# A new order of engine work in a six-layer local-attention kernel, with rotary tables scaled in halves and two scalars read from columns

### Which function is being tuned?

```python
def attn_layer(x, Wqkv, qs, ksc, Wo):
    q, k, v = jnp.split(x @ Wqkv, 3, -1)              # 16 heads of 64
    q = l2norm(q) * qs                                # l2norm: t / max(norm, 1e-12)
    k = l2norm(k) * ksc
    q = q * cos * scale + rotate_half(q) * sin * scale
    k = k * cos * inv + rotate_half(k) * sin * inv
    out = local_attention(q, k, v)                    # window 32, softmax over 64 keys
    return out @ Wo
def ffn_layer(x, g, bln, W1, b1, W2, b2):
    xn = (x - mu) / jnp.sqrt(var + 1e-05) * g + bln
    a, gate = jnp.split(xn @ W1 + b1, 2, -1)
    return a * jax.nn.gelu(gate, approximate=False) @ W2 + b2
for i in range(6):
    x = attn_layer(shift_tokens(x), ...) + x
    x = ffn_layer(shift_tokens(x), ...) + x
```

### Which lines change?

TensorE's list stays in its order, with the projections' waits on fewer of them. ScalarE rounds the next layer's weights after the second copy of the probabilities, not before it, and copies the attention's output ahead of the carried keys. GpSimd scales the rotary table of the next layer in two halves, in two different tiles, each between the two halves' additions of q. VectorE takes the sums of the squares ahead of the inverse sums, an inverse-norm step ahead of the output, the rest of x ahead of the last inverse-norm step, and the variance ahead of the second row maximum. The guard of the norms and the rounding of x read a scalar from a column of SBUF.

```diff
-SPLIT_STEP = {FIRST_TILE[L] - 5 + j: (L, j) for L in range(1, LAYERS) for j in range(PARTS)}
+SPLIT_STEP = {FIRST_TILE[L] + j: (L, j) for L in range(1, LAYERS) for j in range(PARTS)}
...
+            pool.memset(guard[:, :], NORM_GUARD).then_inc(cleared, 1)
...
-            def tables(L):
+            def tables(L, h):
 
                 after(pool, rotated, 4 * (LAST_TILE[L - 2] + 1) if L > 1 else 0)
-                pool.tensor_tensor(tabl[L % 2][:, :, :], tab[:, :, :], scl[:, L:L + 1, :].broadcast_to([P, NT, 4 * DH]), ALU.mult).then_inc(tabs_ready, 1)
+                r = slice(2 * h, 2 * h + 2)
+                pool.tensor_tensor(tabl[L % 2][:, r, :], tab[:, r, :], scl[:, L:L + 1, :].broadcast_to([P, 2, 4 * DH]), ALU.mult).then_inc(tabs_ready, 1)
...
             def weights(g):
-
-                if live(g + 1) and g == FIRST_TILE[TILES[g + 1][0]] and TILES[g][0] + 1 < LAYERS:
-                    tables(TILES[g][0] + 1)
-                if g - 1 in SPLIT_STEP:
-                    weights_low(*SPLIT_STEP[g - 1])
-
-            for g in range(-1, G + 1):
-                if live(g + 1):
-                    add_halves(g + 1, 0, 0)
+                if g in SPLIT_STEP:
+                    weights_low(*SPLIT_STEP[g])
+
+            def table_half(g):
+                if g in SPLIT_STEP and SPLIT_STEP[g][1] < 2:
+                    tables(*SPLIT_STEP[g])
+
+            for g in range(-4, G + 1):
+                if live(g + 4):
+                    table_half(g + 4)
+                if live(g + 1):
                     add_halves(g + 1, 0, 1)
                 if live(g - 1):
                     ffn_inv_deviation(g - 1)
...
                     unit(g + 1, 1)
-                weights(g)
+                if live(g + 4):
+                    weights(g + 4)
+                if live(g + 2):
+                    add_halves(g + 2, 0, 0)
...
             def evac_k(g, b, a):
-                act.wait_ge(k_trans, 2 * g + b + 1)
-                act.wait_ge(k_carried, g + 1)
+                if a == 0:
+                    act.wait_ge(k_trans, 2 * g + b + 1)
+                if a == 0 and b == 0:
+                    act.wait_ge(k_carried, g + 1)
...
-            for g in range(-3, G):
+            for g in range(-5, G):
+                if live(g):
+                    ffn_scale(g)
...
-                weights(g)
                 if live(g + 1):
                     evac_p(g + 1, 1)
+                if live(g + 5):
+                    weights(g + 5)
+                if live(g + 1):
+                    evac_o(g + 1, 0)
                 if live(g + 2):
                     carry_k(g + 2)
-                if live(g + 1):
-                    evac_o(g + 1, 0)
...
                     ffn_square(g + 1)
-                    ffn_scale(g + 1)
...
             def project(g, c):
 
-                pe.wait_ge(xs_low, g + 1)
-                pe.wait_ge(w_low, PARTS * TILES[g][0] + 1 + c // 2)
+                if c == 0:
+                    pe.wait_ge(xs_low, g + 1)
...
+                if c % 2 == 0:
+                    pe.wait_ge(w_low, PARTS * TILES[g][0] + 1 + c // 2)
...
             for g in range(-3, G):
+                if live(g + 2):
+                    project(g + 2, 1)
                 if live(g + 1):
                     transpose_q(g + 1, 0)
...
                     transpose_o(g + 1, 1)
-                if live(g + 3):
-                    project(g + 3, 1)
...
-                v.tensor_scalar(xs[:, g % 2, 0, :], shifted_tokens(xT, t), 1.0, 1.0, ALU.mult, ALU.mult).then_inc(xs_high, 1)
+                v.tensor_scalar(xs[:, g % 2, 0, :], shifted_tokens(xT, t), cst[:, C_ONE:C_ONE + 1], 1.0, ALU.mult, ALU.mult).then_inc(xs_high, 1)
...
-                v.wait_ge(tabs_ready, L + 1)
+                v.wait_ge(tabs_ready, 2 * L + 1 + t // 2)
...
             def guard_sums(g):
                 v.wait_ge(sq_summed, g + 1)
-                v.tensor_scalar(ss[:, :], ss[:, :], NORM_GUARD, None, ALU.max).then_inc(ss_guarded, 1)
+                v.tensor_scalar(ss[:, :], ss[:, :], guard[:, :], 1.0, ALU.max, ALU.mult).then_inc(ss_guarded, 1)
...
                 if live(g):
                     row_sums(g)
-                    inv_sums(g)
                 if live(g + 1):
                     square_sums(g + 1)
                 if live(g - 1):
                     ffn_gated(g - 1, 0)
                 if live(g + 1):
                     guard_sums(g + 1)
+                if live(g):
+                    inv_sums(g)
                 if live(g - 1):
                     ffn_gated(g - 1, 1)
                 if live(g + 1):
                     inv_norms(g + 1, 0)
                 if live(g - 1):
                     ffn_gated(g - 1, 2)
+                if live(g + 1):
+                    inv_norms(g + 1, 1)
                 if live(g):
                     output(g, 0)
                 if live(g + 1):
-                    inv_norms(g + 1, 1)
                     inv_norms(g + 1, 2)
                     inv_norms(g + 1, 3)
...
                     inv_norms(g + 1, 6)
+                if live(g + 2):
+                    rest_of_x(g + 2)
+                if live(g + 1):
                     inv_norms(g + 1, 7)
-                if live(g + 2):
-                    rest_of_x(g + 2)
                 if live(g):
                     output(g, 1)
...
                 if live(g + 1):
                     row_max(g + 1, 0)
+                if live(g):
+                    ffn_variances(g)
+                if live(g + 1):
                     row_max(g + 1, 1)
-                if live(g):
-                    ffn_variances(g)
-                if live(g + 1):
                     shift_by_max(g + 1)
```

More of the change, by code:

```diff
@@ L150, in program @@
         fxn, fsq, fdiag = (sb(n, [P, P]) for n in ("fxn", "fsq", "fdiag"))
-        fvar, frs, exponent = (sb(n, [P, 1]) for n in ("fvar", "frs", "exponent"))
+        fvar, frs, exponent, guard = (sb(n, [P, 1]) for n in ("fvar", "frs", "exponent", "guard"))
         yout = sb("yout", [P, OUT_TILES, D])
@@ L320, in _ @@
                 move_v(g)
-                if g - 2 in SPLIT_STEP and SPLIT_STEP[g - 2][0] + 1 < LAYERS:
-                    split, j = SPLIT_STEP[g - 2]
+                if g + 2 in SPLIT_STEP and SPLIT_STEP[g + 2][0] + 1 < LAYERS:
+                    split, j = SPLIT_STEP[g + 2]
                     load_wqkv(split + 1, j)
@@ L398, in _ @@
             pool.wait_ge(in_tab, 16)
-            tables(0)
+            for h in range(2):
+                tables(0, h)
             pool.wait_ge(k_unit, GROUPS)
@@ L480, in _ @@
             act.wait_ge(x3h_trans, 1)
-            act.wait_ge(cleared, 5)
+            act.wait_ge(cleared, 6)
             for half in range(2):
@@ L880, in _ @@
             pe.wait_ge(f_bias, 2)
-            pe.wait_ge(cleared, 5)
+            pe.wait_ge(cleared, 6)
             for g in range(-3, G):
+                if live(g + 2):
+                    project(g + 2, 1)
                 if live(g + 1):
@@ L1218, in _ @@
             v.wait_ge(x_edge, 1)
-            v.wait_ge(cleared, 5)
+            v.wait_ge(cleared, 6)
             for g in range(-2, G + 1):
@@ L1250, in _ @@
                     inv_norms(g + 1, 6)
-                    inv_norms(g + 1, 7)
                 if live(g + 2):
                     rest_of_x(g + 2)
+                if live(g + 1):
+                    inv_norms(g + 1, 7)
                 if live(g):
@@ L1263, in _ @@
                     row_max(g + 1, 0)
-                    row_max(g + 1, 1)
                 if live(g):
@@ L1267, in _ @@
                 if live(g + 1):
+                    row_max(g + 1, 1)
                     shift_by_max(g + 1)
```

### Where does the old version spend its time?

One profiled execution on the slowest core, in us unless ns is written; L12 is line 12 of the kernel. 1 busy time (PEld: TensorE's weight loads), 2 busy tenths in 40 slices (PEclk: granted clock), 3 DMA queues, 4 the chain that ended last, 5 costly groups with the idle time before them and its releaser, 6 DMA issues.

```text
span 506.7 us, 12194 instructions; the slowest of 8 cores (500.3 to 506.7 us)
## 1 busy us (share of the span) xinstructions
PE 422.7 (83%) x4595; PEld 336.9 (66%) x4595; DVE 381.4 (75%) x818; ACT 330.8 (65%) x595; POOL 318.9 (63%) x227
## 2 busy tenths in 40 slices
PE   2545943589899999899999899998999899999784
PEld 2334832367677778677787777786777687787573
DVE  4489964767878878878878778879789788789432
ACT  2450012257778778778878778887788787787652
POOL 1065520668796677877877966977976977666300
PEclk9996755689999999999999999999999999999985
DMA  7960001735254234553353552444541641341300
GB/s 173 263 215 1 0 10 30 235 70 126 85 125 121 90 84 118 178 126 92 117 128 96 172 145 75 102 127 169 125 126 43 169 118 52 85 118 50 85 1 16
DMA packets 24777, 54.03 MB, mean 107 GB/s; under 512 B 2800, under 2 KB 6896, under 8 KB 24720
## 3 DMA queue, kind: packets, MB, share of 16 engines
q1 hardware_dynamic: 24720, 53.26, 38.6%
HBM read 42.43 MB, written 10.81 MB: 105 GB/s over the span
## 4 chain that ended last, share of the span: by engine, by line
PE 50%; POOL 19%; DVE 12%; issue 12%; ACT 3%; DMA 2%; SPq 1%; POOLq 0%; DVEq 0%
PE ps L716 11%; PE ps L711 9%; POOL u L362 6%; PE ps L762 6%; PE ps L824 6%; PE ps L804 6%; PE ps L861 4%; POOL u L375 4%; PE ps L870 3%; POOL wlo L348 2%; DMA tr<-in_x 2%; POOL frs L380 2%; POOL sq L368 2%; POOL fdiag L385 2%; PE ps L842 1%
## 5 line engine op out<-in xcount | busy, mean ns | idle before, releaser
L1106 DVE TENSOR_TENSOR tr<-ps,tabl 128x1024 f32<-128x1024 f32 x80 | 96.2, 1222 | 40.2 <-ACT sq L492 40.1
L375 POOL TENSOR_TENSOR u<-u,rn 128x1024 f32<-128x1024 f32 x40 | 75.3, 1904 | 67.9 <-DVE rn L952 67.9
L362 POOL TENSOR_TENSOR u<-tr 128x512 f32<-128x512 f32 x80 | 100.5, 1280 | 25.1 <-DVE tr L1106 25.1
L492 ACT ACTIVATE sq<-ps 128x512 f32<-128x512 f32 x80 | 48.0, 600 | 62.7 <-PE ps L711 61.8
L711 PE MATMUL ps<-whi,xs 128*128 128x512 f32 x240 | 78.4, 409 | 0.0
L711 PE MATMUL ps<-wlo,xs 128*128 128x512 f32 x120 | 57.3, 478 | 9.1 <-DVE xs L1095 7.7
L711 PEld LDWEIGHTS ps<-whi,xs 128*128 128x128 f32 x240 | 47.8, 199 | 6.9
L516 ACT ACT_TABLE_LOAD x40 | 51.3, 1283 | 0.7
L368 POOL TENSOR_TENSOR sq<-sq 128x1024 f32<-128x1024 f32 x20 | 47.5, 2375 | 3.7 <-ACT sq L492 3.7
L512 ACT ACTIVATE kT<-ps 64x512 f32<-64x512 f32 x80 | 47.2, 590 | 2.2 <-PE ps L716 0.8
L348 POOL TENSOR_TENSOR wlo<-wraw,whi 128x1024 fp32r<-128x1024 f32 x18 | 42.8, 2384 | 5.4 <-DVE u L1030 5.4
(11 more groups left out here) (172 smaller groups left out, 861.6 us busy)
## 6 DMA issues: line engine op xcount, KB each, us to landing
vf<-v_scratch SPq DMA_DIRECT2D x80, 256.0 KB, 5.0
v_scratch<-vs SPq DMA_DIRECT2D x20, 512.0 KB, 2.6
wraw<-in_wqkv SPq DMA_DIRECT2D x18, 512.0 KB, 4.5
wo<-in_wo SPq DMA_DIRECT2D x6, 512.0 KB, 5.9
w<-in_w SPq DMA_DIRECT2D x6, 341.0 KB, 6.3
vf<-in_w SPq DMA_DIRECT2D x5, 341.0 KB, 9.9
w<-in_w SPq DMA_DIRECT2D x6, 192.0 KB, 6.6
tr<-in_x SPq DMA_DIRECT2D x3, 256.0 KB, 11.7
```

Of the source, the lines that this page charges most:

```text
L362: pool.tensor_tensor(uh[:, j, :, :, lo], th[:, j, :, 0, :, lo], th[:, j, :, 1, :, hi], ALU.add).then_inc(added, 1)
L375: pool.tensor_tensor(x, x, rn[:, g % 2, j * H:(j + 1) * H].unsqueeze(2).broadcast_to([P, H, DH]), ALU.mult).then_inc((q_normed, k_normed)[ ...
L492: act.activation(sq[:, c * 512:c * 512 + 512], ps[:, QK_BANK[c], :], ACT.Square).then_inc(squared, 1)
L1106: v.tensor_tensor(tr[:, c, :, :].rearrange("p s (h d) -> p s h d", d=DH), q, cs, ALU.mult).then_inc(rotated, 1)
```

### How fast was the old version?

| | |
|---|---|
| median of 3 runs | 508.33 us (507.85 to 543.08) |
| the profiled execution | 509.51 us, span 506.7 us on its slowest core |
| busy in the span | PE 83%, VectorE 75%, GpSimd 63%, ScalarE 65% |
| chain that ended last | PE 50%, GpSimd 19%, VectorE 12%, issue 12% |
| granted TensorE clock | 0.930 on the slowest core, nine tenths or more of full speed in the slices from about 115 us on, but for the last |
| largest waits of TensorE in the loop | for the diagonal 16.8 us, for the rounded x 7.7 us |

### Faster or slower?

The edit saved 1.0% of the run time.

The kernel after takes 502.17 us (median of 4 runs, 501.49 to 504.88) against 508.33 (507.85, 508.33 and 513.79): a ratio of 0.9896, 95% interval 0.9873 to 0.9919, so about 1% faster; the two medians alone lie 1.2% apart. Times and ratios in this document leave out executions in a slower state (543.08 us of the kernel before, 529.99 us of one experiment), in which, where the clocks are on record, the cores of one die showed a lower one than the others. The profiled execution took 502.67 us, the span of its slowest core is 500.9.

A forecast was written before the change was run, and what follows sets the result against it. The prediction took TensorE to set the pace in the steady part, standing still for little but GpSimd's diagonal. Its terms summed as 508.3 - 5 (halves) - 3 (guard) + 4 (earlier variance), about 504 us, range 495 to 511.

The forecast's parts named there:

- three terms: Table in halves -5 us, guard's scalar from a column -3 us, variance read before the second row maximum +4 us.
- The earlier variance: VectorE reads the variance before the second row maximum: exponential 0.35 us later, +0.2 us net per tile, +4 us.
- for little but: In a steady step TensorE stands still for little but the 0.42 us wait for GpSimd's diagonal before the spread matmul.
- The column scalar: VectorE's guard falls from 907 ns to perhaps 0.2 us; only 0.15 us per tile credited, -3 us.
- the 0.2 us expected: Duration forecast for VectorE's 32-column guard once it reads its scalar from a column, against 907 ns.
- stays slow: Guard not shortened, later exponential (0.35 us) and last norm step (0.28 us) reach TensorE in 20 tiles: 516 us.
- The halves: GpSimd's rotary table scaled in two halves: 7.5 us less waiting for the diagonal, less about 2.5 us, -5 us.
- The first took TensorE's longest wait for the diagonal: Five waits of about 1.9 us, one per later layer with a whole table, fall by 1.5 us each, 7.5 us.
- The second term: The table halves delay GpSimd's diagonal a little in ten other tiles, costing about 2.5 us.
- strongest way to the other side: Slow guard, later exponential and later last norm step reach TensorE in 20 tiles: +12.6 against -5, 516 us.

### Why was the prediction right in its sum and wrong in its terms?

The kernel was forecast at 504 us and took 502.2, within the range. That the sum came out is luck: of its three terms one was right in sign and too large, one was nothing, and one had the wrong sign, and the errors made up for one another. In what follows a step is the stretch of the loop from one tile's last score matmuls to the next tile's, 19 in all, and a plain step is one without table work that shows.

**The main cause of the 1% is two parts of 2 to 3 us each.** The first is the earlier read of the variance: alone in the kernel before it brought 508.3 to 505.6 us, and taken out of the kernel after it brought 502.2 to 504.2. The second is the table in halves: with the whole table put back the kernel after took 505.3 us. Nothing else of the change was shown to gain. The 19 steps add up: 368.0 us before, 4.1 less by the earlier variance, 1.5 more by the rest of the new order, 2.8 less by the halves, 362.6 after.

**The earlier variance was forecast to cost 4 us, as the exponential comes later, and gains 2.0 to 2.7.** The mechanism forecast is there: TensorE lost its wait of 0.42 us for the diagonal and got one of 0.41 for the exponential. The step that failed is the one that ended the account there, with TensorE standing still "for little but" the diagonal; its waits ahead of the output matmul, 4.9 us over 18 tiles, were put at nothing in this term. The diagonal is not GpSimd's last work in the step: behind it come the fold of the squares and two additions of k's halves, all earlier by about the same 0.32 us. VectorE's guard of the norms, the larger of each sum of squares and a small constant, did not finish while those additions ran: it ended 0.04 us behind an addition in 160 of 160 tiles of each kernel. Behind it in VectorE's list stand the gated products that the output matmul waits for. So an earlier variance frees the guard earlier. With this edit alone the guard ended 0.31 us earlier after the last score matmuls, the last gated product 0.31, the output matmul began 0.28 earlier, and plain steps went from 19.13 to 18.82 us. That the gain runs through the guard was shown by doing the guard as a reduction, which does not stand still (0.21 us in the midst of the additions): with it the kernel took 499.5 us with the variance first and 498.0 with the maximum first, the loops 358.2 and 358.4 us, no gain left in the loop.

The Trainium skill, on the page "SBUF — State Buffer", section "Who interferes with whom", says that VectorE in its two-port modes and GpSimd take a shared pair of ports for a whole instruction and that the other engine "fully blocks"; it lists tensor-scalar instructions among those that can, and the reduction as one that never does. The trace agrees with both: the tensor-scalar guard ends 0.04 us behind GpSimd's addition each time, the reduction takes 0.21 us beside it. That the ports are the reason is the page's account; no run here shows them.

**The column scalar was forecast to make the guard 0.7 us shorter and to bring 3 us; it brought none.** The step that failed took 907 ns for the cost of the instruction's form. Most of it was the time until GpSimd's addition was done. Put back to immediates, the guard took 796 ns as against 794 and the kernel 502.8 us as against 502.2. In the few tiles in which no addition ran beside it, it took 0.23 us with a column (five cores, in the kernel with the whole table put back) and 0.17 with an immediate (one core): the 0.2 us expected is the guard's cost without the standstill, and the column adds to it. The prediction's case of the guard that "stays slow" is what happened, only not with the 516 us that it gave, as the later exponential cost nothing on balance.

**The halves were forecast at 5 us and gave about 3.** The direction was right, both terms were not. The first took TensorE's longest wait for the diagonal, 1.9 us, for the wait of five tiles with a whole table, and let 1.5 of each go. That longest wait comes at 480 us, and the last of the tables starts at 395.7:

```profile
209.02 0.49 PE L842 MATMUL ps<-fdiag,cst 128*128 128x128 f32 x2 [1.68 <-POOL fdiag L385]
...
480.24 0.54 PE L842 MATMUL ps<-fdiag,cst 128*128 128x128 f32 x2 [1.92 <-POOL fdiag L385]
```

The five waits were 1.15 us once and 1.64 to 1.68 four times, against 0.41 to 0.43 in plain steps, and the whole table made its step in the kernel before 0.75 us longer than a plain one once, 1.30 once and 1.26 three times, 5.8 us in all and not 7.5. The second term put the halves at 2.5 us in ten other tiles; they show in seven steps. With the variance behind the second maximum, as in the kernel before, they made these longer by 0.38 us once, 0.56 three times and 0.36 three times, 3.1 us in all: 2.7 less than the whole table. With the variance first they cost 0.68 us once, 0.86 three times and 0.66 three times, 5.2 in all, and the whole table, put back, 1.02 us once and 1.76 to 1.80 four times, 8.1 in all on the cores with no stretch of lower clock: 2.9 less. In layers of three tiles every tile has a weight part ahead of the half, and the layer as a whole gets hardly shorter than with the whole table (58.10 against 58.34 us for three steps). Most of the gain is in the two layers of four tiles, 1.03 and 1.08 us: in the first neither half shows, in the second one half falls into a tile without a weight part and does not show.

**The two parts work side by side.** The earlier variance does nothing in a step where GpSimd is late already: the whole-table steps stayed at 20.38 us with it, and those with a half at 19.5 to 19.7 us with it or without. Only the plain steps get shorter by it, so a whole table costs 1.56 us over a plain step with it and 1.26 without. It gained 4.1 us of the loop where five steps have a whole table, and 3.4 where seven have a half that shows; the halves gain 2.7 us without it and 2.9 with it.

**What stays open.** With the variance and the whole table the same, the loop is 1.5 us longer with the rest of the reordering than without it (365.4 on the cores with no stretch of lower clock, against 363.9), mostly 0.2 to 0.27 us in each of four steps with a whole table and 0.17 in the first step; the two medians, 505.3 and 505.6, do not show this. Two of the moves on VectorE stand in the way of GpSimd. The inverse of the softmax sums, 0.24 us, is now taken between the guard and the gated products, where before it ran ahead of the guard; in a plain step the last gated product comes 0.08 us later by the traces. The rest of the next tile's x is now rounded ahead of the last inverse-norm step, and that step, for which GpSimd's scaling waits, ends 0.22 us later (11.35 against 11.12 us after the last score matmuls). In a step in which GpSimd is late this delay is about what the step grew by. The prediction's strongest way to the other side had counted it in 20 tiles at 0.28 us; plain steps grew by 0.02. That these two moves are the 1.5 us was not tried alone, nor were the moves on ScalarE and TensorE.

### What carries over to other kernels?

Look at where an instruction ends before you believe its duration: one that ends a fixed 0.04 us behind another engine's instruction every time was standing still here, and another form of its operands did not help (794 and 796 ns), while the reduction, which left the standstill, did. When a change moves one engine's work earlier, follow that engine's list to the end of the step before you close the account; here the gain lay behind the last of five GpSimd instructions that follow the variance. And add up the terms of a forecast only after asking for each which steps it can act in: a gain on one engine is nothing in the steps where another is already late.

### What did the runs show of the hardware?

In the kernels before and after, a tensor-scalar instruction of 128 x 32 elements on VectorE took 0.6 to 1.2 us beside additions on GpSimd, and the profile counts the standstill as busy time, not as idle time or as a wait. With a column for its scalar it stands still all the same (794 ns mean, with an immediate 796). A column also costs about 0.06 us without any standstill: the rounding of 128 x 128 elements took 286 ns with one and 227 with an immediate, and the guard of 128 x 32, where no addition ran beside it, 0.23 us and 0.17.

In the kernel with the whole table put back, one step was 0.8 us longer (21.42 to 20.63 us) on five of the eight cores. The windows of core 4, and then of core 0 (stretch and its length, busy us and count of TensorE, its weight loads, VectorE, ScalarE, GpSimd, then granted clock, DMA share, GB/s):

```profile
281.00:285.00 4.00, 2.10 (x8) 1.31 (x7) 3.26 (x4) 3.45 (x5) 3.90 (x4) 0.83 0.63 233
285.00:289.00 4.00, 4.00 (x51) 3.65 (x50) 2.48 (x8) 1.96 (x5) 3.04 (x3) 0.74 0.02 4
```

```profile
281.00:285.00 4.00, 2.77 (x21) 2.55 (x21) 2.91 (x4) 3.52 (x6) 3.90 (x4) 1.00 0.05 18
285.00:289.00 4.00, 3.36 (x49) 2.53 (x48) 3.94 (x12) 2.45 (x5) 1.98 (x2) 1.00 0.32 131
```

The windows do not lie at quite the same place of the step, as core 0 is 1.1 us ahead. On core 4 the granted clock went to its lower level, 1.2 of 2.4 GHz, for 3.4 us, 0.4 us after TensorE had stood 1.90 us for the diagonal; on core 0, behind a wait of 1.86 us, it stayed at 1.00. That the wait brought the lower clock on is not shown: all eight cores waited 1.86 to 1.90 us in this step, and in three other whole-table steps 1.85 to 1.91, at full clock. Why this step on five cores had such a stretch is open.
